# Late edges of a graph kernel packed in units of sixteen groups instead of eight, with an allowance of 200 edges each

## The diff under test

Units of late groups start at groups 24, 32, 48, ..., 192: one of eight groups, then eleven of sixteen, where there were 23 of eight. `DRIFT` goes from 160 to 200 edges a unit. The small tiles of the packing are twice as wide (128 columns) and most of them lie in memory that the first sweep has left. The integer parts of a unit are shown in PSUM in two halves. `final_group` reads a quad's last late group from the piece of the unit that its last group fills, not from the unit's end. The checks on the edge list at the start run over rows of 128 chunks instead of twice 64, and the bank change near the end is placed at the multiple of four that is at most `late_groups - 12`.

```diff
-DRIFT = 160
+DRIFT = 200
+LARGE = 16
...
-    plain_units = PLAIN // UNROLL
-    units = bodies - plain_units
+    unit_at = [PLAIN] + list(range(-(-(PLAIN + 1) // LARGE) * LARGE, groups + 1, LARGE))
+    units = len(unit_at) - 1
+    unit_len = [unit_at[q + 1] - unit_at[q] for q in range(units)]
+    first_turn = [unit_at[q] - PLAIN for q in range(units + 1)]
     room, first_col = [], [PLAIN * CPG]
     for q in range(units):
-        g0 = (plain_units + q) * UNROLL
-        room.append(math.ceil((sum(late_of(g) for g in range(g0, g0 + UNROLL)) + DRIFT) / P))
+        room.append(math.ceil((sum(late_of(g) for g in range(unit_at[q], unit_at[q + 1])) + DRIFT) / P))
         first_col.append(first_col[-1] + room[-1])
...
+            finals = []
+            for k in range(all_quads):
+                last = done_at(k) - 1
+                if last >= PLAIN:
+                    q, h = unit_of(last - PLAIN)
+                    last = (first_col[q] + sum(piece(q, h)) - 1) // CPG
+                finals.append(last if k < 1 or k >= last_quad - 2 else max(last, finals[-1] + 2))
+
             def final_group(k):
-                body = -(-done_at(k) // UNROLL) - 1
-                last_col = (body + 1) * unit_cols - 1 if body < plain_units else first_col[body - plain_units + 1] - 1
-                return last_col // CPG
+                return finals[k]
...
-            bank_change = late_groups - 11
+            bank_change = (late_groups - 12) // 4 * 4
...
-                    def show_parts(q):
-                        dve.wait_ge(step, 8 * q + 7)
-                        nc.vector.tensor_copy(parts_p, parts_i[:, :, :]).then_inc(step, 1)
-                        dve.wait_ge(step, 8 * q + 8)
+                    def show_parts(q, part):
+
+                        after(dve, split, first_turn[q] + part * UNROLL)
+                        dve.wait_ge(step, steps_of[q] + 7 + part)
+                        nc.vector.tensor_copy(parts_p, parts_i[:, :, part * UNROLL * CPG:(part + 1) * UNROLL * CPG]
+                                              ).then_inc(step, 1)
+                        dve.wait_ge(step, steps_of[q] + 8 + part)
...
                     def pick(t):
-                        q, h = divmod(t, UNROLL)
-                        if h == 0:
-                            show_parts(q)
+                        q, h = unit_of(t)
+                        left = unit_len[q] - 1 - h
+                        if h % UNROLL == 0:
+                            show_parts(q, h // UNROLL)
                         split_group(q, h)
                         if h == 2 and q:
                             unpack(q - 1)
-                        if h == 2 and q + 1 < units:
-                            mark_late(q + 1)
                         if h == 4 and q:
                             unpack_last(q - 1)
-                        if h == 5 and q + 1 < units:
+                        if left == 5 and q + 1 < units:
+                            mark_late(q + 1)
+                        if left == 2 and q + 1 < units:
                             keep_totals(q + 1)
-                        if h == 7 and q + 1 < units:
+                        if left == 0 and q + 1 < units:
                             place(q + 1)
```

More of the change, by code:

```diff
@@ L98, in late_of @@
         return P * CPG * (16.0 / 17.0 - early_share * QUAD * front(g))
-    plain_units = PLAIN // UNROLL
-    units = bodies - plain_units
+    unit_at = [PLAIN] + list(range(-(-(PLAIN + 1) // LARGE) * LARGE, groups + 1, LARGE))
+    units = len(unit_at) - 1
+    unit_len = [unit_at[q + 1] - unit_at[q] for q in range(units)]
+    first_turn = [unit_at[q] - PLAIN for q in range(units + 1)]
+    assert unit_at[-1] == groups and all(n % UNROLL == 0 for n in unit_len)
     room, first_col = [], [PLAIN * CPG]
     for q in range(units):
-        g0 = (plain_units + q) * UNROLL
-        room.append(math.ceil((sum(late_of(g) for g in range(g0, g0 + UNROLL)) + DRIFT) / P))
+        room.append(math.ceil((sum(late_of(g) for g in range(unit_at[q], unit_at[q + 1])) + DRIFT) / P))
         first_col.append(first_col[-1] + room[-1])
@@ L111, in piece @@
     def piece(q, h):
-        g0 = (plain_units + q) * UNROLL
+        g0 = unit_at[q]
         before = sum(late_of(g) for g in range(g0, g0 + h))
@@ L116, in piece @@
         return lo_col, min(room[q], math.ceil((after + DRIFT) / P)) - lo_col
-    most = max(piece(q, h)[1] for q in range(units) for h in range(UNROLL))
+    most = max(piece(q, h)[1] for q in range(units) for h in range(unit_len[q]))
+    unit_cols = max(unit_len) * CPG
+    assert unit_cols <= P and widest <= P
     spans, spans_at = [], []
@@ L162, in gnn_kernel @@
         tri_b = sb("tri_b", [P, P], BF16)
-        tri64 = sb("tri64", [P, P])
+        tri_f = sb("tri_f", [P, P])
         zrow = sb("zrow", [P, d])
@@ L185, in gnn_kernel @@
         base_l = sb("base_l", [1, len(spans)], I32)
[L186 to L191, removed]
-        deg_cols = sb("deg_cols", [P, ntiles])
[L193 to L198, removed]
+        late_b = sb("late_b", [P, unit_cols], BF16)
+        base_f = sb("base_f", [1, unit_cols])
+        tot_b = sb("tot_b", [unit_cols, P], BF16)
+        counts_mem = sb("counts_mem", [P, 2 * DUOS * SPAN])
+        deg_cols = sb("deg_cols", [P, ntiles])
+        place_b = sb("place_b", [P, 2, unit_cols], BF16)
         base_1 = sb("base_1", [1, widest])
@@ L265, in gnn_kernel, with second_layer @@
         flat = steps[:, :].rearrange("p (t e) -> p t e", t=etiles)
+        lent = [0]
+        def second_layer(words):
+            lent[0] += words
+            assert lent[0] <= etiles * P
+            return steps[:, lent[0] - words:lent[0]]
+        parts_i = second_layer(TPH * unit_cols).rearrange("p (v c) -> p v c", v=TPH).bitcast(I32)
+        dst_1 = second_layer(unit_cols).bitcast(I32)
+        pos_i = second_layer(unit_cols).bitcast(I32)
+        place_i = second_layer(2 * unit_cols).rearrange("p (k c) -> p k c", k=2).bitcast(I32)
+        away = second_layer(unit_cols)
+        lows = second_layer(2 * widest).rearrange("p (k c) -> p k c", k=2)
+        src_f = second_layer(widest)
+        dst_f = second_layer(widest)
+        picked_later = rdeg[:, 0, 0:etiles]
         apart = halves[:, 0:chunks].rearrange("p (t e) -> p t e", t=etiles)
@@ L487, in _ @@
                                         ALU.add).then_inc(s_dl, 1)
-                nc.vector.tensor_scalar(xt[:, 0, :], lanes[:, :], float(P // 2), part_f[:, 1:2], ALU.is_ge,
-                                        ALU.is_equal).then_inc(s_dl, 1)
+                nc.vector.tensor_scalar(picked_later, count_i[:, 0:etiles], float(PLAIN), None,
+                                        ALU.is_ge).then_inc(s_dl, 1)
                 nc.vector.tensor_scalar(due[:, :], count_i[:, 0:etiles], QUAD / 8.5, -QUAD / 8.5, ALU.mult, ALU.add).then_inc(s_dl, 1)
+                dve.wait_ge(s_dl, 9)
@@ L511, in _ @@
                 nc.vector.tensor_copy(duo_lo[:, :], first_lo).then_inc(s_duov, 1)
-                dve.wait_ge(s_dl, 18)
+                dve.wait_ge(s_dl, 16)
                 dve.wait_ge(s_lo, 1)
@@ L533, in _ @@
                 nc.vector.tensor_reduce(loop_n[:, :], flat, AX, ALU.add).then_inc(s_order, 1)
-                dve.wait_ge(s_dl, 23)
+                dve.wait_ge(s_dl, 21)
                 dve.wait_ge(s_order, 3)
@@ L539, in _ @@
                                                op0=ALU.mult, op1=ALU.add).then_inc(s_dl, 1)
-                dve.wait_ge(s_dl, 24)
+                dve.wait_ge(s_dl, 22)
                 nc.vector.scalar_tensor_tensor(out=lates[:, :], in0=padding[:, :], scalar=20.0, in1=lates[:, :],
                                                op0=ALU.mult, op1=ALU.add).then_inc(s_dl, 1)
-                dve.wait_ge(s_dl, 25)
+                dve.wait_ge(s_dl, 23)
                 nc.vector.tensor_tensor(lates[:, :], lates[:, :], expected[:, :], ALU.subtract).then_inc(s_tot, 1)
                 dve.wait_ge(s_tot, 1)
+                nc.vector.tensor_tensor(lates[:, :], lates[:, :], picked_later, ALU.mult).then_inc(s_tot, 1)
+                dve.wait_ge(s_tot, 2)
                 nc.vector.tensor_tensor(apart, work0, work1, ALU.not_equal).then_inc(s_dl, 1)
@@ L592, in _ @@
                 nc.vector.tensor_reduce(verdict[0:etiles, 5:6], seen[:, 0, :], AX, ALU.min).then_inc(s_dl, 1)
-                dve.wait_ge(s_dl, 40)
+                dve.wait_ge(s_dl, 38)
                 for s in range(1, 9):
-                    n = UNROLL * CPG - s
-                    nc.vector.tensor_tensor(wide_by[:, s - 1, :, 0:n], units_in[:, 3, :, s:s + n], units_in[:, 2, :, 0:n],
+                    n = P - s
+                    nc.vector.tensor_tensor(wide_by[:, s - 1, 0:n], seen[:, 3, s:s + n], seen[:, 2, 0:n],
@@ L603, in _ @@
                 nc.vector.tensor_reduce(verdict[0:etiles, 3:4], gap1, AX, ALU.max).then_inc(s_dl, 1)
-                dve.wait_ge(s_dl, 43)
+                dve.wait_ge(s_dl, 41)
```

(114 more changed lines are left out.)

81 lines of the change are left out of this document (36 added, 45 removed).

## The computation

```python
W = jnp.einsum('rb,bio->rio', w_comp, weight)
h = jnp.einsum('ni,rio->rno', x, W)
x = _layernorm(x + segment_sum(h[etypes, src], dst, 12500) + h_bias)
agg = segment_sum(x[src], dst, 12500)
x = _layernorm(x + (x @ W_self + b_self) + agg / deg[:, None] @ W_neigh)
```

## Where the time went without the edit

| | before |
|---|---|
| median of 3 runs | 4036.84 us (4034.47 to 4039.02) |
| profiled execution: time / span | 4040.8 / 4039.1 us |
| GpSimd busy | 2479.4 us, 61% of the span |
| TensorE matmul / weight load busy | 2222.3 / 2080.1 us (55% / 51%) |
| VectorE busy | 1409.9 us, 35% |
| ScalarE busy | 316.5 us, 8% |
| DMA | 348.61 MB, mean 86 GB/s |
| chain that ended last | PE 28%, another core or an unknown queue 26%, issue 25%, DVE 15% |

### One profiled run, no edit

The page is one execution under the profiler, slowest core; times in us unless marked ns, Lnnn a source line. Parts: engine busy times, 40 slices in busy tenths (PEclk is TensorE's granted clock), DMA queues, the critical chain, the costliest instruction groups (busy, mean ns, idle before and its releaser), DMA issues.

```text
span 4039.1 us, 36266 instructions
## 1 busy us (share of the span) xinstructions
PE 2222.3 (55%) x12654; PEld 2080.1 (51%) x12654; DVE 1409.9 (35%) x3842; ACT 316.5 (8%) x572; POOL 2479.4 (61%) x2620
## 2 busy tenths in 40 slices
PE   2556566655666666665666676614445444434444
PEld 1446556655556565655665666613444343434434
DVE  5233222222222222222222222204455565556435
ACT  1010000000000000000100000100000000000001
POOL 6665556655665566556665666476666666666662
PEclk9676666776777666766776767655555566666666
DMA  4923333323333333333333333211112121222232
GB/s 114 273 62 90 93 95 100 106 86 97 97 101 95 91 102 104 89 89 97 104 100 93 99 99 101 75 50 43 54 53 55 54 60 54 58 55 62 62 75 63
DMA packets 257204, 348.61 MB, mean 86 GB/s; under 512 B 47367, under 2 KB 188688, under 8 KB 257017
## 3 DMA queue, kind: packets, MB, share of 16 engines
q0 software_dynamic: 106960, 267.36, 23.2%
q1 hardware_dynamic: 150056, 78.90, 6.6%
HBM read 315.34 MB, written 43.57 MB: 89 GB/s over the span
## 4 chain that ended last, share of the span: by engine, by line
PE 28%; another core or an unknown queue 26%; issue 25%; DVE 15%; DVEq 2%; ACT 1%; POOL 0%; DMA 0%; SPq 0%; ACTq 0%; POOLq 0%
PE zps L1835 11%; PE yps L1845 4%; DVE acc L1696 3%; PE yps L1860 3%; PE tps L1845 2%; PE zps L1932 2%; DVE acc L1522 2%; DVE acc L1636 2%; DVE acc L1544 2%; DVE acc L1612 2%; PE tps L1826 1%; PE tps L1860 1%; PE zps L1927 1%; DVE acc L1700 1%
## 5 line engine op out<-in xcount | busy, mean ns | idle before, releaser
L1329 POOL DMA_INDIRECT rows<-x_x_rows,src_t x1469 | 1392.4, 948 | 904.2 <-issue 422.8
L1835 PE MATMUL zps<-acc,rows 128*128 128x168 f32 x3328 | 818.3, 404 | 372.5 <-issue 290.1
L1343 POOL DMA_INDIRECT rows<-x_rows,picked_mem x755 | 713.8, 945 | 382.4 <-issue 215.5
L1835 PEld LDWEIGHTS zps<-acc,rows 128*128 128x128 f32 x3328 | 718.5, 263 | 442.5 <-issue 439.9
L1845 PE MATMUL yps<-oh,rows 128*128 128x21 f32 x1920 | 302.4, 284 | 308.3 <-issue 306.0
L1845 PEld LDWEIGHTS yps<-oh,rows 128*128 128x128 f32 x1920 | 315.2, 235 | 293.8 <-issue 293.6
L1544 DVE TENSOR_TENSOR acc<-acc,yps 128x63 f32 (+1 forms) x544 | 118.8, 218 | 923.1 <-remote 794.0
L1522 DVE TENSOR_TENSOR acc<-oh,tps 128x1344 f32<-128x1344 f32 x208 | 323.3, 1554 | 255.8 <-remote 152.5
L1932 PE MATMUL zps<-acc,rows 128*128 128x128 f32 (+1 forms) x1510 | 314.3, 376 | 144.5 <-issue 143.8
L1932 PEld LDWEIGHTS zps<-acc,rows 128*128 128x128 f32 x1510 | 287.3, 283 | 157.5 <-issue 156.5
L1382 ACT COPY acc<-zps 128x672 f32<-128x672 f32 x208 | 149.1, 717 | 2230.6 <-remote 1193.8
(11 more groups left out here) (254 smaller groups left out, 1899.2 us busy)
## 6 DMA issues: line engine op xcount, KB each, us to landing
rows<-x_x_rows,src_t POOLq DMA_INDIRECT x1469
acc<-in_edge_type_dram SPq DMA_DIRECT2D x207, 64.0 KB
rows<-x_rows,picked_mem POOLq DMA_INDIRECT x755
x_x_rows<-in_x_dram SPq DMA_DIRECT2D x20, 576.0 KB
x_x_rows<-zrow SPq DMA_DIRECT2D x20, 576.0 KB
xin<-in_x_dram SPq DMA_DIRECT2D x24, 256.0 KB
x_rows<-xout SPq DMA_DIRECT2D x24, 256.0 KB
out_dram<-xout SPq DMA_DIRECT2D x24, 256.0 KB
```

The costliest lines, as they stand in the source:

```text
L1329: gather = pool.indirect_dma_start(out=wide_rows[:, g % WIDE_SLOTS, c, :], out_offset=None, in_=table, in_offset=bass.IndirectOffsetOnAxis ...
L1343: pool.indirect_dma_start(out=rows[:, j % SLOTS, c, :], out_offset=None, in_=x1_rows[0:n_nodes, :], in_offset=bass.IndirectOffsetOnAxis(ap ...
L1835: last = nc.tensor.matmul(zwins[g % 2][:, c // HALF, c % HALF // 2], slot_rows(g, c), a[:, g % 4, c], start=(c % 2 == 0), stop=(c % 2 == 1))
```

## A guess before measuring

The prediction took GpSimd's gathers to set the second sweep's pace. It summed 22 us for columns, 2 us for VectorE's chores and 1.5 us at the end to about 25 us, so 4012 us, range 4000 to 4028 us.

## Measured

About level: a run takes 0.4% less time than it did.

| | before | changed |
|---|---|---|
| median | 4034.47 us of 9 runs (4031.43 to 4043.52) | 4019.14 us of 9 runs (4013.49 to 4026.98) |
| ratio to before | 1 | 0.996, 95% interval 0.9948 to 0.9972 |
| span of the profiled execution | 4039.1 us | 4015.4 us |
| packed columns gathered | 755 | 739 |

The change gives 16 us, by the interval 11 to 21. The forecast was a gain of 25 us and a time of 4012 us: the direction holds, the time lies in its range of 4000 to 4028 us, the gain is smaller.

What follows compares the result with a forecast made beforehand.

Steps and rivals of the forecast that it cites:

- The number of columns: Second sweep: with twelve units and 200 edges, about 740 packed columns remain of 755, so 15 gathers fewer.
- A gathered column costs 1.455 us of span, whatever else the stretch holds.: Second sweep: from 137 or 138 gathers in each 200 us, every gathered column was priced at 1.455 us of span.
- The same sentence's second half: Second sweep: the claim that a column's 1.455 us holds "whatever else the stretch holds", GpSimd setting the pace.
- 22 us for this term: Second sweep: 15 gathers fewer at 1.455 us each, 22 us gained, all on the path.
- 2 us for VectorE's chores per unit: Second sweep: VectorE's chores and wait for ranks come half as often; 2 us gained, though VectorE isn't the bound.
- 1 to 2 us at the end: End of the kernel: quads before the closing three finish about a group earlier, 1 to 2 us gained.
- The way to the other side: Second sweep: larger units bunch work or delay packing, some 3 us at each of twelve; about 4048 us; slower given 0.04.
- the 3.5 us for chores and end: Second sweep and end: 2 us for VectorE's chores per unit plus 1.5 us for quads finished earlier.

## Looking back

### Why the direction was right and the gain too large

The main cause of the measured outcome: twelve units in place of 23 need 739 packed columns in place of 755, and GpSimd issues 16 gathers fewer. With just the 16 columns put back as empty ones, and everything else of the change kept, the kernel took 4039.65 us, 1.0006 of the kernel before (0.9995 to 1.0018). The price of a column is its gather: 64 empty columns more raised the ratio from 0.996 to 1.015, and with the same 64 columns summed but not gathered it was 0.9948 (0.9931 to 0.9965).

What a gather costs beyond its own time is read from one profile of each kernel, all in us. The pauses are GpSimd's idle time before packed gathers, less the 0.30 us with no visible wait that lie before most gathers ("issue").

| kernel | packed gathers | first to last of them | pauses | last gather to the end |
|---|---|---|---|---|
| before | 755 | 1092.1 | 166.9 | 59.5 |
| changed, 16 empty columns put back | 755 | 1093.9 | 164.3 | 63.8 |
| changed, units of eight groups again | 755 | 1096.0 | 167.2 | 56.3 |
| changed | 739 | 1070.9 | 163.4 | 61.2 |
| changed, 64 columns more, not gathered | 739 | 1073.2 | 166.7 | 53.2 |
| changed, 64 columns more | 803 | 1160.2 | 173.8 | 52.3 |

Point by point:

- **The number of columns.** 740 were forecast, 739 are there. Right to one column: 16 gathers fewer in place of 15.
- **"A gathered column costs 1.455 us of span, whatever else the stretch holds."** As a price of one more column this is a little too high. 1.455 us is the mean of a stretch: 1.25 us for the gather (945 ns busy, 0.30 us to the next) and a share of the pauses that GpSimd makes after about every sixteenth gather. The means of the table give (1160.2 - 1072.1) / 64 = 1.38 us per column from 739 to 803 and (1094.0 - 1072.1) / 16 = 1.37 us from 739 to 755: with a column go its 1.25 us and some 0.13 us of pauses, and the rest of the pauses stays. (Single profiles with the same number of gathers differ by 2 to 4 us.) The timed runs give 1.20 us (64 columns more, gathered and summed; some 1.04 to 1.36) and 1.27 us (the same 64 gathers alone; some 1.1 to 1.45), which do not tell 1.38 us from 1.25 us. They cover the end too, and from the last gather to the end both profiles with the 64 columns are 8 to 9 us shorter than the changed kernel's, which no run explains. So the 16 columns are worth 16 x 1.37 = 22 us in this stretch. The forecast's 22 us for this term is the same number by luck: one column too few at a price some 5% too high.
- **The same sentence's second half.** What else the stretch holds does matter. With each packing matmul doubled by one that adds zeros the kernel took 42 us more than the changed one, and GpSimd's pauses for packed columns rose from 163.4 to 216.9 us. The pace is GpSimd's gathers plus pauses that TensorE's fixed work of packing 184 groups takes part in; the change leaves that work nearly as it was.
- **2 us for VectorE's chores per unit.** This step failed. The chores did shrink: VectorE was busy for 1388.0 us instead of 1409.9 us, and its wait for ranks fell from 50.3 to 22.0 us between 3100 and 3700 us. Nothing of it is seen at the end. At an equal number of columns the kernel with the larger units took 2 us more than the kernel before (from 2 us less to 7 us more). The prediction had called VectorE off the bound and counted time for it all the same.
- **1 to 2 us at the end.** This step failed too. From the last gather to the end it is 61.2 us, before 59.5 us. The new rule reads a last group earlier, but it also keeps quads two groups apart, so quads 19 to 21 end on late groups 108, 110 and 112 of 117, where they ended on 110, 112 and 114 of 119: the same distance from the end. The closing three are finished together after the last group in any case. With units of eight and 160 edges in the changed code, so that rule, bank change and checks alone were new, the ratio was 0.9999 (0.9983 to 1.0014).
- **The way to the other side.** Bunched work at each unit was to cost some 3 us a time, 36 us in all. Putting the columns back bounds the cost of everything but the columns at 7 us.

So of the forecast 25 us the 22 us for the columns are borne out by the profiles, and the 3.5 us for chores and end are not. The timed gain is 16 us, with an interval of 11 to 21 us. The 2 us that the larger units cost at equal columns, if they are real, bring 22 down to 20 us; their allowance also widens the pieces, so that VectorE's multiplications for them take 74.8 us instead of 70.8 us, but no run shows that this is the cost. The 4 us that still differ are less than the scatter: the start to the first gather of the second sweep, in which the six profiled kernels with the changed code run the same first sweep, took 2602.0 to 2621.8 us. This is open; no run resolves 4 us.

This is also how the two profiled executions, which differ by 23.7 us, are to be read: 3.8 us of it lie ahead of the second sweep, well inside that scatter, and only the 19.9 us behind it can be put down to the change.

The Trainium skill has a sentence on such transfers: in "DMA: Bandwidth & Descriptors", section "Anatomy of one DMA — SWDGE (gpsimd) path", the fixed cost of a DMA from GpSimd is some 2.0 us and most of it is waiting for completion, not setup. By its fit, an estimate from that page, a gather of 64 KB would take 2.0 + 0.15 = 2.15 us if each had to be waited for. The runs measure 1.27 us per gather here, and the trace starts them 1.25 us apart: the next gather starts before 2.15 us are over, so they are not waited for one by one. How long one gather takes to land no run here shows.

### What to carry to other kernels

The mean time per item of a stretch need not be the price of one item. Split it into the issuer's own step and its pauses, and ask what the pauses belong to; here some 1.38 of 1.455 us went with the item, 1.25 us of it the issuer's step. A row that names the three largest waits can leave one out: take the pauses as all idle time less "issue", as here 3.7 us in one kernel were as large as the difference in question. To price an item, add many empty ones and then take only the gather away from them: 64 gathers gave 82 us, where the 16 of the change lie near the scatter. Time saved on an engine off the bound is not added to a forecast. When gathers are one per packed column, rounding and allowances per unit are real work: fewer, larger units save them as long as the packing still keeps ahead.

### What the runs showed of the hardware

GpSimd's gathers go in a rhythm that neither the changed units nor the additional groups to sum altered much: between 3000 and 3600 us there are 136 to 140 of them in each 200 us. In the changed kernel they start 1.25 us apart, and then one waits. GpSimd's timeline there:

```profile
3186.53 0.94 POOL L1369 DMA_INDIRECT rows<-x_rows,picked_mem  x1 [3.21 <-remote]
3187.78 0.94 POOL L1369 DMA_INDIRECT rows<-x_rows,picked_mem  x1 [0.30 <-issue]
...
3205.63 0.94 POOL L1369 DMA_INDIRECT rows<-x_rows,picked_mem  x1 [0.30 <-issue]
3210.22 0.94 POOL L1369 DMA_INDIRECT rows<-x_rows,picked_mem  x1 [3.65 <-PE zps L1967]
```

Sixteen gathers start from the end of the one wait to the beginning of the next, and 23.7 us lie between the two ends. TensorE, which frees the slots that GpSimd waits for, works at two quite different speeds. From TensorE's timeline in the kernel before, sixteen of the packing matmuls in a quick stretch, and then single ones, 41 us later:

```profile
3248.47 0.69 PE L1902 MATMUL yps<-acc 128*128 128x28 bf16 x16
...
3289.04 0.19 PE L1902 MATMUL yps<-acc 128*128 128x28 bf16 x1 [1.18 <-issue]
3290.45 0.18 PE L1902 MATMUL yps<-acc 128*128 128x28 bf16 x1 [1.22 <-issue]
3291.84 0.19 PE L1902 MATMUL yps<-acc 128*128 128x28 bf16 x1 [1.21 <-issue]
3293.23 0.19 PE L1902 MATMUL yps<-acc 128*128 128x28 bf16 x1 [1.21 <-issue]
```

Matmuls of one shape start 0.04 us apart in the one and 1.4 us apart in the other, with nothing in between that the profile shows ("issue"). This slow stretch lasts from 3284.8 us to 3294.7 us and ends during a pause of GpSimd's; but eight packing matmuls ran in 0.37 us at 3282.8 us, just before it, and GpSimd started gathers 1.25 us apart then as well as during it. Whether the gathers hold TensorE's instructions back, and by what, was not tried; it would help to say what the 163 us of pauses are.
